# Packing three parts of every score product into one stack of 96 rows, in a kernel of token mixer, banded attention and routed experts

## The chip, the core and the metric

The kernel runs on one core of a Trainium2 chip. The metric is the device time in microseconds (us) of one execution. TensorE multiplies, ScalarE and VectorE empty its PSUM banks, GpSimd scatters rows and SP issues most transfers.

## What is computed

```python
h = token_mixer(x)                    # causal filter of 32 taps, then two 256 x 256 products, 8 sequences
q, k, v = split(layernorm(h) @ W_qkv) # 16 heads of 16, window of 64 keys
scores = einsum("bhsd,bhtd->bhst", q, k) / 4 + window_mask
h = h + (softmax(scores) @ v) @ W_out
logits = layernorm(h) @ router_w.T    # 8 experts, the best 2 of each row
out = h + sum over the 2 experts of gate * (silu(g) * u) @ w_out   # g, u = layernorm(h) @ w_in + b_in
```

All is float32. The kernel reaches it with TensorE's faster float32 format (called F32R in the code), which keeps fewer bits: it splits a number into a high part (the number cast to that format) and a low part (the rest), and adds high*high, high*low and low*high.

## The kernel before

The program runs nine turns: turn t works on the head of sequence t (filter, queries, keys, values, scores, attention) and on the tail of sequence t-1 (output product, second norm, router, scatter of rows to expert slots). Turn 0 has no tail, and turn 8 only a tail. Then the experts run over 104 tiles of 128 rows. Each engine's program is written out by hand, and semaphores tie them together; `ACT_ORDER` and `DVE_ORDER` list the order in which ScalarE and VectorE empty the PSUM banks, of which each has three in a ring (`RING`).

A sequence has 768 columns in 12 blocks of 64 queries; a block sees 128 keys. The 16 heads are two chunks of 8 (`c`, with 128 rows of queries or keys). A group `g` is one chunk for one half of the sequence, so there are four groups of six blocks, and 24 pairs of group and block. These are worked on twice:

- *Fills* (`block_scores(f)`, f = 0 to 23) compute scores from high parts alone, for the row maxima: a mask product of 512 columns, and four products of 128 columns, one for each pair of heads. VectorE takes the maxima (`row_maxima`). The moving key columns meet queries that lie in `q_blocks`, which holds each head's rows in columns of its own and zeros in the rest. SP builds it with transfers of 48 KB, one for each head (`place_queries(g)`); it has room for three groups (`SLOTS`). Fills 0 to 11 run ahead of the loop, 12 to 23 in it at the steps of `FILL_AT`.
- *Maxima* are turned by TensorE (`maxima_back(g)`), copied by ScalarE, and put by SP (`place_maxima(g)`) as two bfloat16 rows under a mask operand, so that the score product subtracts them. `MAXIMA_AT` gives the steps: group 3 at step 17, needed at step 18.
- *Score steps* (`scores(m)`, m = 0 to 23) make exact scores with four products of 512 columns: the mask with the maxima (L1047), high*high (L1051), high*low (L1052) and low*high (L1053). ScalarE takes the exponential, and `values(m-2)` multiplies by the values, from `v_a` or from its shifted copy `v_b`, which two transfers of SP fill.

`split_high` and `split_low` split the experts' input weights after the last turn, once SP has loaded them to `w_in_staged`. In the first turn GpSimd writes mask operands (`masks_late`), while VectorE writes the first norm's rows (`norm_rows`).

Of the kernel before, what the change touches and what calls it, by code (L numbers as in the profile page):

```python
# [39 lines left out]
HEAD_STEPS, TAIL_STEPS = 16, 14  # L40
# [8 lines left out]
SLOTS = 3  # L49
PARTS = 2  # L50
UNITS = SCORES // 2
EARLY_FILLS = 2 * STEPS
FILL_AT = {1: 12, 2: 13, 3: 14, 4: 15, 5: 16, 6: 17, 11: 18, 12: 19, 13: 20, 14: 21, 15: 22, 16: 23}
MAXIMA_AT = {8: 2, 17: 3}
# [8 lines left out]
             + [("query", g) for g in range(CHUNKS)] + [("key", k) for k in range(3)]  # L63
# [56 lines left out]
def token_mixer_and_attention(nc, x, wv, bv, wo_t, bo, decay_rev, w_qkv, w_out, router_t,  # L120
# [4 lines left out]
    with ExitStack() as ctx:  # L125
# [12 lines left out]
        ident_b = sb("ident_b", [P, P], BF16)  # L138
        band = sb("band", [P, BANDW])
        query_pick = sb("query_pick", [P, P], BF16)  # L140
        key_mask = sb("key_mask", [P, 2, PAIRS, P], BF16)
        query_mask = sb("query_mask", [W + PARTS, 2, P], BF16)
# [28 lines left out]
        q_split = sb("q_split", [P, CHUNKS, 2, HALF], F32R)  # L171
        k_high = sb("k_high", [P, DC, KP], F32R)
        k_low = sb("k_low", [P, DC, KP], F32R)

        q_blocks = shared["q_blocks"]
        v_a = shared["v_a"]
        v_b = shared["v_b"]
        qmask_and_max = shared["qmask_and_max"]
        neg_max = sb("neg_max", [P, CHUNKS, BLKS])
        max_rest = sb("max_rest", [P, CHUNKS, BLKS])  # L180
        max_parts = sb("max_parts", [P, CHUNKS, PARTS, BLKS], BF16)
        max_t = sb("max_t", [PARTS * BLKS, CHUNKS, P], BF16)

        probs = sb("probs", [P, 3, HC, W])[:, :, :, :]
        out_t = sb("out_t", [P, NT // 2, 4, P])
# [10 lines left out]
        rest_rows = probs.rearrange("p r h q -> p (r h q)")[:, 0:ROW]  # L196
# [34 lines left out]
        wait_for = sb("wait_for", [1, TILES])  # L231
        wait_parts = st[:, :, :].rearrange("p c s -> p (c s)")[0:1, 0:TILES * E].rearrange("p (t e) -> p t e", e=E)
        reach_sum = sb("reach_sum", [1, TILES])
        jump_sum = sb("jump_sum", [1, TILES])
        tile_start = sb("tile_start", [1, TILES])
# [13 lines left out]
        masks_ready = sem("masks_ready")  # L249
# [29 lines left out]
        k_rounded = sem("k_rounded")  # L279
        q_placed = [sem(f"q_placed_{g}") for g in range(CHUNKS)]  # L280
        v_shifted = sem("v_shifted")
        parts_ready = sem("parts_ready")
# [44 lines left out]
        N_MAX = PARTS * 16  # L327
        N_CONSTS = 10
# [11 lines left out]
        def _(sp):  # L340
# [11 lines left out]
            def turn(t):  # L352
# [7 lines left out]
                if not has_tail:  # L360
                    sp.wait_ge(heads_zeroed, SLOTS + 2)

                def place_queries(g):
                    sp.wait_ge(dve_copied, dve_has(t, "query", g))
                    for a in range(HC):
                        sp.dma_start(q_blocks[a * HD:(a + 1) * HD, g % SLOTS, :, :, a, :].rearrange(
                                         "p l j q -> p (l j) q").bitcast(F32),
                                     q_split[a * HD:(a + 1) * HD, g, :, :].rearrange(
                                         "p l (j q) -> p (l j) q", q=W).bitcast(F32)).then_inc(q_placed[g], 16)

                def place_maxima(g):
                    sp.wait_ge(act_copied, act_has(t, "maxima", g))
                    for k in range(PARTS):
                        sp.dma_start(qmask_and_max[W + k:W + k + 1, g % 2, :].rearrange("p (b s) -> p b s", s=P),
                                     max_t[k * BLKS:(k + 1) * BLKS, g, :]).then_inc(max_placed[g], 16)

                sp.wait_ge(probs_used, probs_before(t))
                sp.sem_inc(sp_passed, 1)
# [6 lines left out]

                place_maxima(0)
                place_maxima(1)
                sp.wait_ge(act_filled, filled_count(ACT_ORDER, ACT_HEAD, t, "scores", STEPS - 1))
                sp.sem_inc(sp_passed, 1)
                place_queries(3)  # L390
                place_maxima(2)
                sp.wait_ge(act_filled, filled_count(ACT_ORDER, ACT_HEAD, t, "scores", 2 * STEPS - 1))
                sp.sem_inc(sp_passed, 1)
                place_maxima(3)
                sp.sem_inc(sp_passed, 1)
# [6 lines left out]
            sp.wait_ge(probs_used, probs_before(B))  # L402
            sp.wait_ge(scattered[1], (B - 1) * N_SCATTER)
# [19 lines left out]
        def _(pool):  # L423
# [11 lines left out]
            def load_x(b):  # L435
# [7 lines left out]
            pool.memset(ident_b[:, :], 1.0).then_inc(pool_chain, 1)  # L443
            pool.memset(query_pick[:, :], 1.0).then_inc(pool_chain, 1)
            pool.memset(key_mask[:, :, :, :], 0.0).then_inc(pool_chain, 1)
            pool.wait_ge(pool_chain, 5)
            pool.affine_select(ident_b[:, :], ident_b[:, :], [[-1, P]], ALU.is_equal, 0.0, base=0,
                               channel_multiplier=1).then_inc(max_consts, 1)
            pick = query_pick[:, :].rearrange("p (a q) -> p a q", a=2)
            pool.affine_select(pick, pick, [[0, 2], [-1, W]], ALU.is_equal, 0.0, base=0,  # L450
# [5 lines left out]
            pool.wait_ge(pool_chain, 6)  # L456
            pool.affine_select(km, km, [[0, 2 * PAIRS], [-1, P]], ALU.is_ge, -BIG, base=W,
                               channel_multiplier=1).then_inc(pool_chain, 1)
            pool.wait_ge(pool_chain, 7)
# [4 lines left out]
            def masks_late():  # L464
                pool.memset(qmask_and_max[0:W, :, :], 1.0).then_inc(pool_chain, 1)
                pool.memset(query_mask[0:W, :, :], 0.0).then_inc(pool_chain, 1)
                pool.memset(ones_b[:, :], 1.0).then_inc(pool_chain, 1)
                pool.wait_ge(pool_chain, 10)
                for g in range(2):
# [178 lines left out]
        def _(dve):  # L648
# [24 lines left out]
            def turn(t):  # L673
# [121 lines left out]
                if has_tail:  # L795
                    norm_rows(h2, xn2_cols, 1, t - 1)
# [114 lines left out]
        def _(pe):  # L911
# [18 lines left out]
            def turn(t):  # L930
# [207 lines left out]
                if not has_tail:  # L1138
                    pe.wait_ge(max_consts, 3)
# [385 lines left out]
```

## Time and profile before

| | |
|---|---|
| median of 3 runs | 1209.83 us (1207.06 to 1212.68) |
| the profiled execution | 1217.81 us, its span 1216.1 us |
| TensorE busy | 1052.4 us, 87% of the span |
| VectorE, ScalarE, GpSimd busy | 630.9, 360.6, 328.9 us |
| granted TensorE clock, mean | 0.92 of 2.4 GHz |
| turns 0 to 7 | to about 819 us, 98.9 us for a middle turn |
| the tail of the last sequence, then the experts | from 819 us, and from 885 us to the end |

Busy shares are means over stages with different limits. The stage that a change touches has to be read by itself: what each engine does there, and which wait ends last. Terms below are made against the profiled execution.

### The profile page before, as it was taken

Reading aid. Unit: us, or ns where it says so; the run is one execution under the profiler, and the core shown is the slowest. Engines: PE = TensorE matmul, PEld = TensorE weight load, DVE = VectorE, ACT = ScalarE, POOL = GpSimd, SP = SyncE. Lnnn points to the kernel's source line nnn. Section 1 sums busy time; section 2 is a strip of 40 time slices with the busy share of each in tenths; the row PEclk is TensorE's granted clock in tenths of the full one; section 3 lists DMA queues with packets and bytes.
Section 4 is the critical chain, followed back from the end, with each engine's and each line's share of the span. In section 5 each row is a group of like instructions: output and inputs, shape, how many; then the busy total and the mean of one; then the engine's idle time right before and its main releaser. Section 6 shows DMA issues by size and latency. Waiting matters only on the chain. (4 is left out here: it accounts for less than half of the span.)

```text
span 1216.1 us, 23977 instructions
## 1 busy us (share of the span) xinstructions
PE 1052.4 (87%) x8061; PEld 808.9 (67%) x8125; DVE 630.9 (52%) x1655; ACT 360.6 (30%) x733; POOL 328.9 (27%) x287
## 2 busy tenths in 40 slices
PE   4688999999899899899899989985089999999990
PEld 3366776776677677678677667754067777887870
DVE  3743545365265355454536436533656666676650
ACT  4122223223232222222222323222133443443430
POOL 3400100400310310230040031031434555555541
PEclk9689989999899998998999999896589999999995
DMA  2220130140141132123114013119435566666547
GB/s 89 47 47 12 54 64 15 56 114 16 54 104 27 50 81 50 33 82 62 20 61 105 16 54 83 24 47 375 129 66 92 91 95 95 95 96 95 90 71 220
DMA packets 107058, 93.57 MB, mean 77 GB/s; under 512 B 63160, under 2 KB 100160, under 8 KB 106072
## 3 DMA queue, kind: packets, MB, share of 16 engines
q1 hardware_dynamic: 83600, 53.00, 18.1%
q0 software_dynamic: 22016, 37.85, 15.8%
q10 hardware_dynamic: 1360, 1.58, 0.4%
q8 instruction: 57, 0.93, 0.4%
q14 instruction: 25, 0.20, 0.1%
HBM read 37.28 MB, written 42.15 MB: 65 GB/s over the span
## 5 line engine op out<-in xcount | busy, mean ns | idle before, releaser
L533 POOL DMA_INDIRECT x_slots<-xn,slot_now x96 | 96.2, 1002 | 405.0 <-DVE slot_now L764 374.1
L1285 POOL DMA_INDIRECT sums<-y,rows x104 | 161.8, 1556 | 146.0 <-DVE y L1346 111.9
L587 ACT ACTIVATE probs<-act_bank 128x512 f32<-128x512 f32 x192 | 114.7, 597 | 270.6 <-PE act_bank L1053 270.6
L809 DVE TENSOR_REDUCE neg_max<-dve_bank 128x4 f32<-128x512 f32 x192 | 126.4, 689 | 131.9 <-PE dve_bank L1028 131.0
L1028 PE MATMUL dve_bank<-k_high,q_blocks 128*128 128x128 f32 x768 | 137.5, 315 | 0.0
L1051 PE MATMUL act_bank<-q_blocks,k_high 128*128 128x512 f32 x192 | 124.7, 649 | 0.0
L1028 PEld LDWEIGHTS dve_bank<-k_high,q_blocks 128*128 128x128 f32 x768 | 120.3, 199 | 5.6
L1409 PE MATMUL y_bank<-x_h_xn,prod_t 128*128 x416 | 107.9, 383 | 0.0
L1047 PE MATMUL act_bank<-qmask_and_max,query_mask 66*128 66x512 bf16 x192 | 81.9, 427 | 26.5 <-DMA qmask_and_max<-max_t 26.4
L1402 PE MATMUL in_bank<-w_in_high,rows_high 128*128 x208 | 92.6, 445 | 3.7 <-issue 3.4
L820 DVE COPY out_t<-out_bank 128x256 f32<-128x256 f32 x96 | 40.6, 423 | 103.9 <-PE out_bank L1068 103.9
L943 PE MATMUL dve_bank<-xnt,wqkv_sb 128*128 128x384 f32 (+2 forms) x256 | 87.6, 502 | 6.1 <-ACT xnt L581 6.1
L1326 DVE TENSOR_TENSOR hid<-in_bank,biases 128x512 f32<-128x512 f32 x104 | 71.9, 692 | 38.7 <-PE in_bank L1402 38.5
L1402 PE MATMUL in_bank<-w_in_high,rows_low 128*128 x208 | 83.6, 402 | 0.0
L1402 PE MATMUL in_bank<-w_in_low,rows_high 128*128 x208 | 83.4, 401 | 0.0
L1053 PE MATMUL act_bank<-q_blocks,k_low 128*128 128x512 f32 x192 | 83.1, 433 | 0.0
L1052 PE MATMUL act_bank<-q_blocks,k_high 128*128 128x512 f32 x192 | 83.1, 433 | 0.0
L1346 DVE SCALAR_TENSOR_TENSOR y<-biases,rows,y_bank 128x256 f32<-128x256 f32 x104 | 50.0, 480 | 58.4 <-PE y_bank L1409 58.4
L1305 ACT COPY prod_t<-turn_bank 128x256 f32<-128x256 f32 x104 | 38.7, 373 | 138.4 <-PE turn_bank L1428 138.4
L943 PEld LDWEIGHTS dve_bank<-xnt,wqkv_sb 128*128 128x128 f32 x256 | 49.2, 195 | 43.4 <-issue 18.0
L1409 PEld LDWEIGHTS y_bank<-x_h_xn,prod_t 128*128 128x128 f32 x416 | 71.8, 193 | 5.6
L1386 PE MATMUL row_bank<-ident,rows 128*128 128x128 f32 x208 | 40.9, 279 | 34.4 <-DMA rows<-x_slots 34.1
(189 smaller groups left out, 1739.4 us busy)
## 6 DMA issues: line engine op xcount, KB each, us to landing
rows<-x_slots SPq DMA_DIRECT2D x104, 129.0 KB, 2.5
q_blocks<-q_split SPq DMA_DIRECT2D x256, 48.0 KB, 2.4
sums<-h_kept SPq DMA_DIRECT2D x8, 768.0 KB, 3.7
out<-sums SPq DMA_DIRECT2D x8, 736.0 KB
x_h_xn<-in_x POOLq DMA_DIRECT2D x8, 640.0 KB, 5.0
w_in_staged<-in_w_in_t SPq DMA_DIRECT2D x1, 4096.0 KB, 21.5
v_b<-v_a SPq DMA_DIRECT2D x8, 408.0 KB, 3.9
v_b<-v_a SPq DMA_DIRECT2D x8, 340.0 KB, 5.2
```

What stands on the lines that cost most here:

```text
L533: pool.indirect_dma_start(out=x_slots, out_offset=bass.IndirectOffsetOnAxis(ap=slot_now[:, k, i:i + 1], axis=0), in_=xn2[:, i, :], in_offs ...
L587: act.activation(probs[:, m % 3, :, :], bank.rearrange("p (h q) -> p h q", h=HC), ACT.Exp).then_inc(act_copied, 1)
L809: dve.tensor_reduce(neg_max[:, g, j * PAIRS:(j + 1) * PAIRS], bank.rearrange("p (a k) -> p a k", a=PAIRS), AX.X, ALU.max, negate=True).the ...
L943: last = pe.matmul(out, stationary(c), moving(c), start=(c == 0), stop=(c == DC - 1))
L1028: last = pe.matmul(bk[:, pair * P:(pair + 1) * P], q_blocks[:, g % SLOTS, 0, j, 2 * pair:2 * pair + 2, :].rearrange("p a q -> p (a q)"), k ...
L1047: pe.matmul(bk, query_mask[:, min(n, 1), :], qmask_and_max[:, g % 2, j * HC * W:(j + 1) * HC * W], start=True, stop=False)
L1051: pe.matmul(bk, k_high[:, c, keys], queries[0], start=False, stop=False)
L1052: pe.matmul(bk, k_high[:, c, keys], queries[1], start=False, stop=False)
L1053: pe.matmul(bk, k_low[:, c, keys], queries[0], start=False, stop=True).then_inc(act_filled, 1)
L1285: pool.indirect_dma_start(out=sums, out_offset=bass.IndirectOffsetOnAxis(ap=rows[:, k, D + 1:D + 2].bitcast(mybir.dt.uint32), axis=0), in_ ...
L1402: last = pe.matmul(in_bank[:, k % 2, :], r[:, k % 2, c, :], w[:, c, bass.ds(e, 1), :], start=(n == 0), stop=(n == len(parts) - 1))
L1409: last = pe.matmul(y_bank[:, k % 2, 0:D], prod_t[:, k % 2, c, :], w_out_sb[:, c, bass.ds(e, 1), :], start=(c == 0), stop=(c == DC - 1))
```

## The change

Queries, keys and maxima are laid out otherwise, and three of the four products of a score step become one with more rows.

A pair of heads has 32 rows. For each pair the key operand `k_stack` holds 96 rows: of every head row the low part and twice the high part. The query operand `q_stack` holds high, high and low. One product over the 96 rows adds low*high, high*high and high*low. Row 96 of `k_stack` is all ones, and row 96 of `q_stack` takes the maxima, in one part. A score step is then one mask product of 512 columns, and four products of 128 columns over 97 rows. A fill uses the same stacks without row 96. ScalarE writes the high part twice in one instruction (768 columns for 384 before); VectorE subtracts as before.

SP builds both stacks: `place_keys(c)` is new, four transfers of 32 rows x 9,216 bytes to 96 rows x 3,072 bytes, for each of two chunks; a transfer of `place_queries` has 48 rows for 32 (72 KB for 48 KB). All four groups have room, and SP waits for no score step any more. Keys are now projected ahead of queries. Fills 12 to 23 stand at steps 0 to 11, and the maxima of groups 2 and 3 at steps 7 and 13 (8 and 17 before). The three VectorE instructions that split a group's maxima are gone. The expert weights' staging area now overlaps `q_split` and `k_split`, which are free once both stacks are placed, so SP issues that load in the last turn. The wait for the scatters' end moves from the end of VectorE's turn to just ahead of the second norm's rows.

```diff
-FILL_AT = {1: 12, 2: 13, 3: 14, 4: 15, 5: 16, 6: 17, 11: 18, 12: 19, 13: 20, 14: 21, 15: 22, 16: 23}
-MAXIMA_AT = {8: 2, 17: 3}
+FILL_AT = {m: EARLY_FILLS + m for m in range(2 * STEPS)}
+MAXIMA_AT = {7: 2, 13: 3}
...
+                def place_keys(c):
+                    sp.wait_ge(dve_copied, dve_has(t, "key", 2 * c + 1))
+                    for pair in range(PAIRS):
+                        sp.dma_start(k_stack[0:PACK, c, pair, W:KP].bitcast(F32),
+                                     k_split[2 * HD * pair:2 * HD * (pair + 1), c, :, :].bitcast(F32)
+                                     ).then_inc(k_placed[c], 16)
...
                     for a in range(HC):
-                        sp.dma_start(q_blocks[a * HD:(a + 1) * HD, g % SLOTS, :, :, a, :].rearrange(
-                                         "p l j q -> p (l j) q").bitcast(F32),
-                                     q_split[a * HD:(a + 1) * HD, g, :, :].rearrange(
-                                         "p l (j q) -> p (l j) q", q=W).bitcast(F32)).then_inc(q_placed[g], 16)
+                        row = PACK // 2 * (a % 2)
+                        sp.dma_start(q_stack[row:row + PACK // 2, g, :, a // 2, a % 2, :].bitcast(F32),
+                                     q_split[a * HD:(a + 1) * HD, g, :, :].bitcast(F32)).then_inc(q_placed[g], 16)
...
-            sp.wait_ge(probs_used, probs_before(B))
-            sp.wait_ge(scattered[1], (B - 1) * N_SCATTER)
+            for c in range(DC):
+                sp.wait_ge(k_placed[c], B * N_KEYS)
+            for g in range(CHUNKS):
+                sp.wait_ge(q_placed[g], B * N_PLACE)
             sp.dma_start(shared["w_in"], w_in_t.rearrange("(c p) e n -> p c e n", p=P)).then_inc(w_in_loaded, 16)
...
             def masks_late():
-                pool.memset(qmask_and_max[0:W, :, :], 1.0).then_inc(pool_chain, 1)
...
-                for g in range(2):
-                    im = qmask_and_max[0:W, g, :].rearrange("p (j q) -> p j q", q=W)
-                    pool.affine_select(im, im, [[0, STEPS * HC], [-1, W]], ALU.is_equal, 0.0, base=0,
-                                       channel_multiplier=1).then_inc(masks_ready, 1)
...
                 def scores(m):
...
                     bk = act_open("scores", m)
-                    pe.matmul(bk, query_mask[:, min(n, 1), :], qmask_and_max[:, g % 2, j * HC * W:(j + 1) * HC * W],
-                              start=True, stop=False)
-                    keys = slice(n * W, n * W + P)
-                    queries = [q_blocks[:, g % SLOTS, part, j, :, :].rearrange("p a q -> p (a q)") for part in range(2)]
-                    pe.matmul(bk, k_high[:, c, keys], queries[0], start=False, stop=False)
-                    pe.matmul(bk, k_high[:, c, keys], queries[1], start=False, stop=False)
-                    pe.matmul(bk, k_low[:, c, keys], queries[0], start=False, stop=True).then_inc(act_filled, 1)
+                    pe.matmul(bk, query_mask[:, min(n, 1), :], query_pick[:, :, :].rearrange("p a q -> p (a q)"),
+                              start=True, stop=False, skip_group_check=True)
+                    for pair in range(PAIRS):
+                        last = pe.matmul(bk[:, pair * P:(pair + 1) * P], k_stack[0:PACK + 1, c, pair, n * W:n * W + P],
+                                         q_stack[0:PACK + 1, g, j, pair, :, :].rearrange("p a q -> p (a q)"),
+                                         start=False, stop=(pair == PAIRS - 1), skip_group_check=True)
+                    last.then_inc(act_filled, 1)
```

On TensorE, the end of the step after which the last group's maxima are turned reads so before (step 17; L1068 is `values`, L1038 the turn of the maxima, and the last row begins step 18, which needs them):

```order
L1047 MATMUL act_bank<-qmask_and_max,query_mask 128x512
L1051 MATMUL act_bank<-q_blocks,k_high 128x512
L1052 MATMUL act_bank<-q_blocks,k_high 128x512
L1053 MATMUL act_bank<-q_blocks,k_low 128x512
L1068 MATMUL out_bank<-probs,v_a 17x64 x8
L1038 MATMUL act_bank<-ident_b,max_parts 48x128
L1047 MATMUL act_bank<-qmask_and_max,query_mask 128x512
```

and so now (step 13; L1046 is `values`, L1017 the turn, and the last rows begin step 14):

```order
L1057 MATMUL dve_bank<-ident,out_t 128x128 x4
L1025 MATMUL act_bank<-query_pick,query_mask 128x512
L1028 MATMUL act_bank<-q_stack,k_stack 128x128 x4
L1046 MATMUL out_bank<-probs,v_a 17x64 x8
L1017 MATMUL act_bank<-ident,neg_max 24x128
L1025 MATMUL act_bank<-query_pick,query_mask 128x512
L1028 MATMUL act_bank<-q_stack,k_stack 128x128 x4
```

Four products of 512 columns became one of 512 and four of 128, and four more steps now stand between the turn of the last maxima and step 18.

In SP's queue, the part from the second turn's start to the last query group reads so before (L366 is `place_queries`, L374 `place_maxima`):

```order
L356 DMA sums<-h_kept 128x6x256
L366 DMA q_blocks<-q_split 16x12x64 x16
L382 DMA v_b<-v_a 64x1632
L383 DMA v_b<-v_a 64x1360
L366 DMA q_blocks<-q_split 16x12x64 x8
L374 DMA qmask_and_max<-max_t 1x24x128 x4
```

and so now (L358 is `place_keys`, L366 `place_queries`, L371 `place_maxima`):

```order
L348 DMA sums<-h_kept 128x6x256
L358 DMA k_stack<-k_split 96x1x768 x8
L366 DMA q_stack<-q_split 48x6x64 x16
L380 DMA v_b<-v_a 64x1632
L381 DMA v_b<-v_a 64x1360
L366 DMA q_stack<-q_split 48x6x64 x8
L371 DMA q_stack<-max_t 1x24x128
```

The eight transfers of keys stand ahead of all queries, and the first group's maxima behind 24 query transfers of one and a half times the size, as they stood behind 24 before.

## Rows read from the trace of the kernel before

**Rows 1.** Busy time by stage of a middle turn; granted clock, DMA share and GB/s last.
```profile
422.83:457.86 35.03, 33.87 (x170) 27.12 (x170) 18.46 (x53) 10.94 (x21) 8.27 (x8) 1.00 0.32 81
457.86:470.00 12.14, 11.75 (x86) 11.12 (x86) 8.48 (x18) 1.41 (x4) 0.00 (x0) 0.91 0.49 99
470.00:521.70 51.70, 47.49 (x574) 32.52 (x581) 21.86 (x77) 14.93 (x27) 9.50 (x11) 0.92 0.12 31
```

**Rows 2.** Waits over the whole run: total us, times, longest.
```profile
PE act_bank L1047 <- DMA qmask_and_max<-max_t: 26.4, 9, 3.0
```

**Rows 3.** TensorE in time, one plain score step: start us, us, instruction.
```profile
415.27 0.39 PE L1047 MATMUL act_bank<-qmask_and_max,query_mask 66*128 66x512 bf16 x1
...
416.28 0.42 PE L1068 MATMUL out_bank<-probs,v_a 128*17 128x64 f32 x16
416.63 0.39 PE L1047 MATMUL act_bank<-qmask_and_max,query_mask 66*128 66x512 bf16 x1
```

**Rows 4.** TensorE in time, the turn's first twelve fills.
```profile
457.86 0.74 PE L1028 MATMUL dve_bank<-k_high,q_blocks 128*128 128x128 f32 x4
...
459.07 0.39 PE L1025 MATMUL dve_bank<-key_mask,query_pick 128*128 128x512 bf16 x1
...
459.70 0.39 PE L1025 MATMUL dve_bank<-key_mask,query_pick 128*128 128x512 bf16 x1
```

**Rows 5.** TensorE in time, steps 17 to 20 of the turn before.
```profile
406.39 0.23 PE L1038 MATMUL act_bank<-ident_b,max_parts 128*48 128x128 bf16 x1
409.68 0.48 PE L1047 MATMUL act_bank<-qmask_and_max,query_mask 66*128 66x512 bf16 x1 [3.05 <-DMA qmask_and_max<-max_t]
...
413.91 0.39 PE L1047 MATMUL act_bank<-qmask_and_max,query_mask 66*128 66x512 bf16 x1
```

**Rows 6.** SP's queue in time: issue of transfers, start us, us, count last.
```profile
406.95 1.50 SPq L374 DMA_DIRECT2D qmask_and_max<-max_t  x2
...
450.03 5.16 SPq L366 DMA_DIRECT2D q_blocks<-q_split  x8
...
457.31 0.52 SPq L382 DMA_DIRECT2D v_b<-v_a  x1
...
458.51 7.67 SPq L366 DMA_DIRECT2D q_blocks<-q_split  x8
```

**Rows 7.** Stretches with one kind of transfer; the last two columns are DMA share, GB/s.
```profile
458.50:460.50 2.00, 2.00 (x18) 1.92 (x17) 1.86 (x3) 0.25 (x1) 0.00 (x0) 1.00 1.00 199
442.00:444.00 2.00, 2.00 (x8) 1.21 (x7) 1.81 (x12) 0.72 (x2) 0.01 (x1) 1.00 1.02 334
450.03:455.19 5.16, 5.16 (x25) 4.55 (x24) 3.33 (x8) 1.74 (x4) 0.16 (x1) 1.00 0.46 75
```

**Rows 8.** Transfers by line: count, KB each, median us from issue to landing.
```profile
q_blocks<-q_split SPq DMA_DIRECT2D x256, 48.0 KB, 2.4
...
w_in_staged<-in_w_in_t SPq DMA_DIRECT2D x1, 4096.0 KB, 21.5
```

**Rows 9.** TensorE in time, the query and key products.
```profile
440.89 10.59 PE L943 MATMUL dve_bank<-xnt,wqkv_sb 128*128 128x384 f32 x32 [0.78 <-ACT xnt L581]
```

**Rows 10.** Groups of instructions: busy us, mean ns of one; idle before.
```profile
L607 ACT ACTIVATE q_split<-dve_bank 128x384 fp32r<-128x384 f32 x32 | 15.7, 491 | 35.3 <-PE dve_bank L943 35.3
```

**Rows 11.** VectorE and GpSimd in time, first turn; the last row is a middle turn.
```profile
28.72 14.91 DVE L706 TENSOR_SCALAR x_h_xn<-x_h_xn,moments,rstd 128x256 f32<-128x256 f32 x6 [1.49 <-POOL rstd L503]
...
35.91 6.19 POOL L471 TENSOR_SCALAR_AFFINE_SELECT qmask_and_max<-qmask_and_max 64x3072 bf16<-64x3072 bf16 x2
...
436.88 2.28 DVE L706 TENSOR_SCALAR x_h_xn<-x_h_xn,moments,rstd 128x256 f32<-128x256 f32 x6 [1.49 <-POOL rstd L503]
```

**Rows 12.** TensorE, ScalarE and VectorE in time, the last turn's tail.
```profile
837.30 5.29 PE L943 MATMUL out_bank<-rt_sb,st 128*128 128x8 f32 x24 [0.68 <-ACT st L581]
...
845.11 2.94 ACT L568 CAST w_in_high<-w_in_staged 128x1024 fp32r<-128x1024 f32 x3 [7.86 <-DMA w_in_staged<-in_w_in_t]
...
849.60 0.20 DVE L717 COPY logits<-out_bank 128x48 f32<-128x48 f32 x1
```

More of the change, by code:

```diff
@@ L62 @@
 DVE_ORDER = ([("h", k) for k in range(3)] + [("proj", k) for k in range(3)]
-             + [("query", g) for g in range(CHUNKS)] + [("key", k) for k in range(3)]
+             + [("key", k) for k in range(CHUNKS)] + [("query", g) for g in range(CHUNKS)]
              + [("max", f) for f in range(EARLY_FILLS)])
@@ L170, in token_mixer_and_attention @@
         xnt = sb("xnt", [P, DC, SP_])
[L171 to L175, printed above, removed]
+        q_split = shared["q_split"]
+        k_split = shared["k_split"]
+        q_stack = shared["q_stack"]
+        k_stack = shared["k_stack"]
         v_a = shared["v_a"]
         v_b = shared["v_b"]
-        qmask_and_max = shared["qmask_and_max"]
+        probs = shared["probs"]
+        out_t = shared["out_t"]
         neg_max = sb("neg_max", [P, CHUNKS, BLKS])
[L180 to L185, printed above, removed]
+        max_t = sb("max_t", [BLKS, CHUNKS, P], F32R)
         recip = sb("recip", [P, 2, H])
@@ L591, in maxima @@
                     bank = fill("maxima", g)
[L592 removed]
+                    act.copy(max_t[:, g, :], bank[0:BLKS, 0:P]).then_inc(act_copied, 1)
                 if has_head:
@@ L596, in turn @@
                 if not has_tail:
-                    for r in range(SLOTS - 1):
-                        act.copy(q_blocks[:, r, :, :, :, :].rearrange("p l j a q -> p (l j a q)"),
-                                 zero[:, 0:1].to_broadcast([P, 2 * HC * HALF])).then_inc(heads_zeroed, 1)
+                    act.wait_ge(ident_ready, 1)
+                    act.copy(k_stack[PACK:PACK + 1, :, :, :].rearrange("p c a s -> p (c a s)"),
+                             ident[PACK:PACK + 1, PACK:PACK + 1].to_broadcast([1, DC * PAIRS * KP])).then_inc(heads_zeroed, 1)
                 if has_tail:
@@ L649, in _ @@
             dve.memset(x_sb[96:P, NT - 1, :], 0.0).then_inc(tail_zeroed, 1)
+            dve.memset(k_stack[0:PACK, :, :, 0:W].bitcast(F32), 0.0).then_inc(heads_zeroed, 1)
             dve.wait_ge(small_in, 32)
@@ L784, in turn @@
                 if has_head:
+                    for k in range(CHUNKS):
+                        c, half = divmod(k, 2)
+                        cols = slice(half * HALF, (half + 1) * HALF)
+                        bank = fill("key", k)
+                        dve.wait_ge(k_rounded, t * CHUNKS + k + 1)
+                        dve.tensor_tensor(k_split[:, c, 0, cols], bank[:, 0:HALF], k_split[:, c, 1, cols],
+                                          ALU.subtract).then_inc(dve_copied, 1)
                     for g in range(CHUNKS):
@@ L954, in project_keys @@
                 def project_keys():
-                    def weight(c, m):
-                        return wqkv_sb[:, c, D + m * P:D + (m + 1) * P]
-                    for k in range(3):
-                        bk = dve_open("key", k)
-                        if k < 2:
-                            last = product(bk[:, 0:512], lambda c: weight(c, k), lambda c: xnt[:, c, 0:512])
-                        else:
-                            for m in range(2):
-                                last = product(bk[:, m * 256:(m + 1) * 256], lambda c: weight(c, m),
-                                               lambda c: xnt[:, c, 512:SP_])
+                    for k in range(CHUNKS):
+                        m, half = divmod(k, 2)
+                        last = product(dve_open("key", k)[:, 0:HALF], lambda c: wqkv_sb[:, c, D + m * P:D + (m + 1) * P],
+                                       lambda c: xnt[:, c, half * HALF:(half + 1) * HALF])
                         last.then_inc(dve_filled, 1)
```

195 lines of the change are left out of this document (91 added, 104 removed).

## The prediction

> **What bounds the kernel now.** I read first how a middle turn splits into stages: products, norms and projections take 35.03 us, the first twelve fills 12.14, and the loop of 24 score steps 51.70 [rows 1]. In the loop TensorE is busy for 47.49 us, VectorE for 21.86 and ScalarE for 14.93, so TensorE sets the pace there, but for what it waits for. The table of waits names that: the maxima's transfer held it nine times, 26.4 us in all [rows 2]. Then I followed TensorE through one plain step, one fill and one such wait, SP's queue through the head of a turn, and last the two ends of the program, where the change touches other engines.
>
> **The score step.** A plain step runs from 415.27 to 416.63, 1.36 us; its value products begin at 416.28 and take the last 0.35, so the four score products cost 1.01 us [rows 3]. The new form, a mask product of 512 columns and four F32R products of 128, is in the trace already: it is a fill, and one takes 0.63 us (459.07 to 459.70) [rows 4]. Rows of contraction (97 for 128) change nothing that these rows show. That is 0.38 us a step and 9.1 a turn. ScalarE does not take the place of TensorE: it was busy 14.93 us, and the loop would still last 38. A bound above: if time went by columns alone, 1,024 of 2,048 leave 0.51 us, a gain of 0.50 a step; below: none, if the shape were slower in this place.
>
> The Trainium skill (TensorE: Matmul & The Clock Gate, Back-to-back issue gap) gives about 81 ns for a weight load with a product of 128 columns in a sustained stream. By it (my estimate) the step would cost 0.54 us with its mask at 0.21, and the sum would fall by another 17 us; the fill's rows say 0.63, and I keep to them.
>
> **The wait for the last maxima.** They are turned at 406.39, and step 18 begins at 409.68 after 3.05 us of idle; it and the next step then need 4.23 us (409.68 to 413.91) where two plain ones take 2.72, 1.5 more [rows 5]. Now four steps stand between the turn and the use, 4 x (0.63 + 0.35) = 3.9 us and more with what else is there, and one transfer is issued for two (the pair took 1.50 us on SP [rows 6], so 0.75 goes): the chain of 3.29 shrinks to some 2.5. Saved: 26.4 / 9 + 1.5, about 4.5 a turn. Loop together: 13.6 a turn, 109 us in eight turns.
>
> **The stacks.** This is what the change adds, and no row shows it. The projections begin at 440.89 and make eight results in 10.59 us, 1.32 each [rows 9]. Two keys are done by 443.5; ScalarE's copy of 768 columns is under twice the 0.49 us of 384 [rows 10], and VectorE's subtraction follows, so SP can issue the first keys near 445. Eight transfers bring 2.36 MB. The nearest row is the pair of value shifts, which also go from SBUF to SBUF with half of the partitions or fewer at one end: 199 GB/s with the DMA engines full [rows 7], 11.9 us. With DRAM at one end the engines moved 334 GB/s [rows 7], 7.1 us. I take the first. Movement began about 1 us after an issue, so the keys are through at 458; the queries stand behind them in the same queue. SP runs about two transfers ahead when bytes pile up, and then needs 0.65 us each (8 in 5.16) [rows 6]: the last of group 0 is issued at 461.3 and lands 2.4 us later [rows 8], at 463.6, where TensorE wanted to begin at 457.86 [rows 4]. Behind it come group 1 (5.2 us), the shifts (1.2) and group 2, which takes 7.67 right behind them [rows 6], then the first maxima at 476 and their landing 2 us on, 478. The score loop, which began at 470.00, needs these: it slips by about 8 us. With the faster rate SP's own issues set it: group 0 lands at 457.7, the maxima near 471, a slip of 1.3. I take 6.5, near the slow end, since the destination spreads over 96 partitions: 52 us in eight turns. Fills 12 and later need group 2 after that point, so they wait for nothing more; group 3 and the later maxima have whole steps of room.
>
> The Trainium skill (SBUF — State Buffer, The DMA port swizzle) speaks against the stacks: 32 partitions reach only 8 of 16 ports, as 64 do, for about 218 GB/s. By that (my estimate) the keys take 10.8 us, the slip is some 7, and the result 1141. The 199 GB/s of rows 7, from half of the partitions, agrees.
>
> **The two ends.** In turn 0 the six instructions of the first norm's rows take 14.91 us, in a middle turn 2.28; GpSimd's two selects on the mask operand run from 35.91 for 6.19 us beside them [rows 11]. These selects and the memset ahead of them are gone. Of the 12.6 us I take 9, since GpSimd's smaller constants stay; bounds 0 and 12.6. At the other end the router's products finish at 842.59, but VectorE copies logits only at 849.60, because the weight splits ahead of them in its order wait for a load, which lands at about 845 [rows 12]. That load takes 21.5 us [rows 8]; issued at step 13, it has eleven steps and the tail's first 18 us. Saved 7.0, down to 0 if it crowds other loads.
>
> **At nothing.** The three split instructions of VectorE per group: the loop waits for SP now. The wait for the scatters ahead of the second norm's rows: it blocks these rows and the first maxima behind them, but comes some 30 us into a head of 35.03 [rows 1], later than the old place at the turn's end; if scatters last beyond that, each us costs one per turn.
>
> **The sum.** 109 - 52 + 9 + 7 = 73 us. The profiled execution took 1217.81 us, which gives 1145. It lies 8.0 above the median of the runs, 1209.83, so I forecast 1137.
>
> **Rivals.**
> *The stacks stay hidden.* If the keys move at the 334 GB/s of rows 7, the slip is 1.3 for 6.5: 42 us less, 1095. For it: 96 partitions at one end. Against: the shifts ran with full engines and no faster than 199.
> *The stacks make it slower.* The keys' source has 32 partitions, half of the shifts' 64. If the rate halves with them, to 100 GB/s, the keys take 23.6 us and the slip is 19: 8 x 19 = 152 against 125 saved, 1237. It decides from a slip of 15.6, which is 20.5 us for the keys, 115 GB/s. Against it: query transfers leave just 16 partitions, and moved 75 GB/s with the engines 0.46 busy [rows 7], so 163 if full.
> *The last maxima still come late,* because ScalarE and SP reach them later than before. Then the 4.5 us a turn stay: 36 more, 1173. Against it: the order gives the chain 3.9 us, where it had none.
> *The change has no effect,* since VectorE or ScalarE takes TensorE's place in the loop: 1209. Their 21.86 and 14.93 us of 51.70 speak against it.
>
> **How the numbers follow.** The forecast (keys at 180 to 230 GB/s, 1115 to 1160): 0.5. Hidden stacks (1080 to 1115): 0.22. Late maxima, or stacks slower by some us (1160 to 1200): 0.18. Slower by the stacks: 0.06. No effect: 0.02. The rest, 0.02, lies below 1080. The range, 1090 to 1175, reaches halfway into both neighbours. Half a per cent, about 6 us, is what a measurement of this kernel can tell from no change: faster 0.92, same 0.02, slower 0.06.
>
> **What would show it.** Right: a plain step near 0.98 us; no wait for maxima at step 18; fills that begin some 5 us late behind `k_stack` or `q_stack` transfers, and a wait for the first group's maxima; norm rows of the first turn under 6 us; logits copied as soon as the router is done. Wrong: keys landing within 7 us of their first issue, or later than 18; a plain step above 1.2 us; SP needing more than 0.8 us for a query transfer of 48 rows; waits of TensorE for VectorE in steps 0 to 11.

## The result and the profile after

The changed kernel takes 1329.12 us (median of 4 runs, 1323.94 to 1334.75) where the kernel before, run beside it, takes 1211.26: a ratio of 1.0979, interval 1.0922 to 1.1035, so 9.8% slower. The forecast was 1137. Of the experiments below, one run each of e4 (1343.27 us), e9 (1159.12) and e10 (1320.74) lay over 1.5% above the fastest of its kernel, and the ratios leave such runs out.

Two lines of the page of the changed kernel: TensorE's busy time, and the clock granted to it in 40 slices, in tenths.

```profile
PE 1175.0 (88%) x8221; PEld 977.3 (73%) x8317; DVE 614.0 (46%) x1565; ACT 384.1 (29%) x741; POOL 318.4 (24%) x282
...
PEclk9758955975995696598579556956757999999996
```

TensorE has fewer columns to multiply, yet it is busy for longer. In each turn, three to four slices long, one or two of them stand at 5 or 6: near half of the clock. The stages of a middle turn, cut as in [rows 1] (head, fills with the router's products, loop), say where; the columns are the same, the granted clock third from the end.

```profile
355.19:394.91 39.72, 34.11 (x171) 27.13 (x169) 18.63 (x54) 14.55 (x23) 11.77 (x12) 1.00 0.53 136
394.91:413.98 19.07, 18.96 (x84) 17.94 (x87) 8.29 (x12) 0.51 (x2) 0.00 (x0) 0.52 0.74 129
413.98:469.27 55.29, 54.16 (x594) 45.59 (x604) 21.16 (x71) 15.06 (x27) 5.99 (x6) 0.64 0.05 17
```

Against [rows 1] the head is longer by 4.69 us, the fills by 6.93 and the loop by 3.59, where 13.6 less had been forecast. The head kept its clock; the fills ran at 0.52 for 0.91, the loop at 0.64 for 0.92. The granted clock has two levels, 2.4 GHz and half of it, so the time at the lower one is twice what is missing from 1: 2 x 0.48 x 19.07 + 2 x 0.36 x 55.29 = 58 us of a turn, against 2 x 0.09 x 12.14 + 2 x 0.08 x 51.70 = 10 before.

TensorE in time: first a plain step late in the turn before, then the first fills of this one.

```profile
345.16 0.42 PE L1046 MATMUL out_bank<-probs,v_a 128*17 128x64 f32 x16
345.51 0.39 PE L1025 MATMUL act_bank<-query_pick,query_mask 128*128 128x512 bf16 x1
...
346.22 0.42 PE L1046 MATMUL out_bank<-probs,v_b 128*17 128x64 f32 x16
...
395.02 0.77 PE L1008 MATMUL dve_bank<-k_stack,q_stack 96*128 96x128 f32 x4 [4.56 <-issue]
395.61 0.64 PE L1004 MATMUL dve_bank<-key_mask,query_pick 128*128 128x512 bf16 x1
...
396.79 0.65 PE L1004 MATMUL dve_bank<-key_mask,query_pick 128*128 128x512 bf16 x1
```

A plain step at the upper level takes 1.06 us (345.16 to 346.22), near the 0.98 forecast and well under the 1.36 of [rows 3]. But the first fill comes after 4.56 us of idle time, and the fills behind it take 1.18 us each (395.61 to 396.79) where [rows 4] show 0.63. The row gives "issue" as what ended the wait, so the profile has no event for it there; what was late stands in SP's queue (start, us, count):

```profile
377.78 9.12 SPq L358 DMA_DIRECT2D k_stack<-k_split  x8
386.94 11.05 SPq L366 DMA_DIRECT2D q_stack<-q_split  x16
...
406.73 0.82 SPq L371 DMA_DIRECT2D q_stack<-max_t  x1
```

Eight key transfers leave by 386.90, and the queries of two groups by 397.99; group 0, half of them, had to land. The first maxima were issued at 406.73, in time for the loop at 413.98. In all eight turns the clock fell in this wait or within 0.6 us behind it.

VectorE in time at the two ends: the norm rows of the first turn,

```profile
27.63 2.87 DVE L697 TENSOR_SCALAR x_h_xn<-x_h_xn,moments,rstd 128x256 f32<-128x256 f32 x6 [1.49 <-POOL rstd L488]
```

and of the tail the second norm's rows and the copy of the logits:

```profile
960.91 2.03 DVE L697 TENSOR_SCALAR xn<-h_kept,moments,rstd 128x256 f32<-128x256 f32 x6 [9.39 <-DMA x_slots<-xn,slot_now]
...
970.53 0.21 DVE L702 COPY logits<-out_bank 128x48 f32<-128x48 f32 x1 [0.91 <-PE out_bank L928]
```

The first turn's norm rows take 2.87 us for 14.91 [rows 11]. In the tail the logits are copied 0.04 us after the router's last product (965.20 + 5.29), as forecast; but the rows ahead of them waited 9.39 us for the scatters of the last turn, where 1.48 us of waiting for GpSimd had stood before.

In seven of the eight turns the clock came back near the last step of the loop that carries a fill. In the middle turn cut above that fill begins at 449.21 and ends near 450.5, and the plain steps behind it run at the upper level from 453.62 on:

```profile
449.00:452.00 3.00, 3.00 (x36) 2.55 (x26) 1.12 (x2) 0.55 (x2) 0.00 (x0) 0.50 0.00 0
452.00:455.00 3.00, 3.00 (x41) 2.44 (x33) 1.11 (x3) 1.17 (x3) 0.00 (x0) 0.73 0.00 0
456.00:464.00 8.00, 8.00 (x162) 6.58 (x162) 2.89 (x11) 3.99 (x7) 2.70 (x3) 1.00 0.12 39
```

Last, the one turn in which the clock stayed down to the end: its steps 0 to 11 and what leads to them, its plain steps, the filter products of the next turn, and what follows.

```profile
736.80:790.00 53.20, 53.18 (x340) 47.06 (x348) 21.36 (x59) 7.59 (x15) 0.00 (x0) 0.50 0.27 48
790.00:821.80 31.80, 31.09 (x338) 24.96 (x342) 8.22 (x25) 8.03 (x14) 9.26 (x11) 0.50 0.10 35
821.90:826.00 4.10, 4.10 (x20) 4.10 (x19) 0.68 (x2) 0.59 (x1) 2.67 (x3) 0.54 0.33 120
826.00:830.00 4.00, 4.00 (x25) 3.69 (x25) 0.69 (x1) 1.17 (x2) 0.00 (x0) 1.00 0.04 13
```

For 85 us TensorE was busy almost without a gap, and the clock did not come back. It came back during the 4 us of filter products, 160 columns each.

### The profile page after: what moved, and what is told of

Its sections match the earlier page's. It is cut to its first block and busy times, and to the rows that moved or that the text cites. A ratio compares the mean times of both kernels' runs of the same rounds, so it can differ in the third digit from the quotient of the medians.

```text
span 1333.2 us, 24276 instructions
## 1 busy us (share of the span) xinstructions
PE 1175.0 (88%) x8221; PEld 977.3 (73%) x8317; DVE 614.0 (46%) x1565; ACT 384.1 (29%) x741; POOL 318.4 (24%) x282
## 5 line engine op out<-in xcount | busy, mean ns | idle before, releaser
L1008 PE MATMUL dve_bank<-k_stack,q_stack 96*128 96x128 f32 x768 | 240.6, 475 | 37.8 <-issue 31.7
L798 DVE TENSOR_REDUCE neg_max<-dve_bank 128x4 f32<-128x512 f32 x192 | 132.8, 692 | 252.8 <-PE dve_bank L1008 252.8
L1008 PEld LDWEIGHTS dve_bank<-k_stack,q_stack 96*128 96x128 f32 x768 | 208.2, 331 | 17.5
L1028 PE MATMUL act_bank<-q_stack,k_stack 97*128 97x128 f32 x768 | 209.5, 413 | 0.0
L1028 PEld LDWEIGHTS act_bank<-q_stack,k_stack 97*128 97x128 f32 x768 | 175.7, 281 | 14.6
L928 PE MATMUL dve_bank<-xnt,wqkv_sb 128*128 128x384 f32 x256 | 87.0, 499 | 6.1 <-ACT xnt L568 6.1
L1025 PE MATMUL act_bank<-query_pick,query_mask 128*128 128x512 bf16 x160 | 90.6, 566 | 0.0
L1004 PE MATMUL dve_bank<-key_mask,query_pick 128*128 128x512 bf16 x129 | 82.0, 636 | 0.0
```

What stands on the lines that cost most here:

```text
L798: dve.tensor_reduce(neg_max[:, g, j * PAIRS:(j + 1) * PAIRS], bank.rearrange("p (a k) -> p a k", a=PAIRS), AX.X, ALU.max, negate=True).the ...
L928: last = pe.matmul(out, stationary(c), moving(c), start=(c == 0), stop=(c == DC - 1))
L1004: pe.matmul(bk, query_pick[:, 0:2, :].rearrange("p a q -> p (a q)"), key_mask[:, min(n, 1), :, :].rearrange("p a k -> p (a k)"), start=Tru ...
L1008: last = pe.matmul(bk[:, pair * P:(pair + 1) * P], q_stack[0:PACK, g, j, pair, :, :].rearrange("p a q -> p (a q)"), k_stack[0:PACK, c, pai ...
L1025: pe.matmul(bk, query_mask[:, min(n, 1), :], query_pick[:, :, :].rearrange("p a q -> p (a q)"), start=True, stop=False, skip_group_check=True)
L1028: last = pe.matmul(bk[:, pair * P:(pair + 1) * P], k_stack[0:PACK + 1, c, pair, n * W:n * W + P], q_stack[0:PACK + 1, g, j, pair, :, :].re ...
```

## The experiments

Theory A: the 4.56 us of idle time ahead of the first fill let the clock fall, and the packed fills and steps (one product of 512 columns, then four of 128, each behind a weight load of its own) do not bring it back, as two of the old score steps, of 2,048 columns each, did within 4.23 us ([rows 5]). Rival B: the transfers, the wait itself or slow products of 96 rows are the cost. Rival C: any such wait costs this much, whatever follows it.

Medians, ratio to the kernel before run beside each (interval in brackets), and one middle turn of each, cut as above (us, granted clock); the last column is worked out as above, from the fills and the loop:

| | us | ratio | head | fills, router | loop | us at the lower level |
|---|---|---|---|---|---|---|
| before | 1211 to 1219 | 1 | 35.03 | 12.14, 0.91 | 51.70, 0.92 | 10 |
| after | 1329.12 | 1.098 [1.092, 1.104] | 39.72 | 19.07, 0.52 | 55.29, 0.64 | 58 |
| e1_dense_wait | 1321.01 | 1.084 [1.079, 1.089] | 35.22 | 22.91, 0.72 | 56.16, 0.63 | 54 |
| e2_dense_both | 1197.18 | 0.983 [0.978, 0.987] | 35.21 | 17.79, 0.95 | 42.38, 0.94 | 7 |
| e3_before_idle | 1398.12 | 1.148 [1.141, 1.154] | 49.99 | 20.04, 0.50 | 51.94, 0.91 | 29 |
| e4_two_masks (one run) | 1323.11 | - | 39.99 | 24.36, 0.50 | 51.71, 0.87 | 38 |
| e5_dense_loop | 1228.55 | 1.013 [1.007, 1.019] | 39.49 | 19.41, 0.51 | 42.50, 0.94 | 24 |
| e6_rows_128 | 1321.99 | 1.090 [1.073, 1.106] | 39.64 | 19.63, 0.50 | 55.97, 0.63 | 61 |
| e7_order, fourth / sixth turn | 1200.34 | 0.990 [0.985, 0.994] | 35.00 | 17.91, 0.81 / 14.69, 1.00 | 39.23, 1.00 / 57.55, 0.70 | 7 / 35 |
| e8_order_rank | 1283.51 | 1.058 [1.045, 1.071] | 35.00 | 16.27, 0.90 | 58.11, 0.68 | 40 |
| e9_best | 1139.48 | 0.937 [0.933, 0.941] | 35.21 | 16.93, 0.90 | 39.17, 1.00 | 3 |
| e10_order_alone | 1283.50 | 1.056 [1.048, 1.063] | 35.31 | 18.87, 0.67 | 51.79, 0.69 | 45 |
| e11_before_idle_short | 1301.55 | 1.072 [1.067, 1.078] | 39.23 | 20.04, 0.50 | 52.24, 0.90 | 30 |
| e12_late_load | 1145.78 | 0.943 [0.936, 0.951] | | | | |

**Dense products in the wait, and ahead of the loop.** e1 has the first of these edits, e5 the second, e2 both (the code is shortened):

```diff
 def block_scores(f):
+    bk = dve_open("max", f)
+    for _ in range(20 if f == 0 else 0):
+        pe.matmul(bk, query_pick..., key_mask..., start=True, stop=True)
     if j == 0:
         pe.wait_ge(k_placed[c], ...); pe.wait_ge(q_placed[g], ...)
...
 def scores(m):
+    bk = act_open("scores", m)
+    for _ in range(12 if m == 0 else 0):
+        pe.matmul(bk, query_mask..., query_pick..., start=True, stop=True)
     if j == 0:
         pe.wait_ge(max_placed[g], ...)
```

> The changed kernel, with 20 mask products of 512 columns in each turn's wait for the first stacks (the bank they write is written anew by the first fill), so that TensorE does not stand idle there for 4.6 us. Theory A (the idle time lets the clock fall to the lower level, and the packed fills and steps, one product of 512 columns and four of 128 behind a weight load each, do not bring it back for some 57 us of a turn): the first twelve fills run at the upper level, 0.63 us each for 1.20, and at least 8 x 7 = 55 us come back, 1275; if the clock also holds through the router's products and steps 0 to 11, some 8 x 26, 1120. Rival B (the stacks' transfers and the idle time they cause are the cost, or 96-row products are slow by themselves): fills stay at 1.20 us, 1329.

> As e1_dense_wait, and 12 mask products more ahead of the first score step, behind the router's products of 8 columns. Theory A: the clock is at the upper level in the fills and again from the first steps on, 1329 less about 8 x 25 = 1130. If the packed steps lose a clock that they have been given, the time is near that of e1. Rival B: 1329 plus 8 x 5 = 1370.

> The changed kernel with only the 12 mask products ahead of the first score step, none in the wait for the stacks: e2_dense_both less its other half. Theory A (a stretch of dense products brings the clock back, and the packed steps keep what they are given): the fills stay at the lower level, 12 x 0.57 = 7 us a turn more than e2, the loop runs at the upper one: 1197 + 55 = 1250. If the loop's clock in e2 came from the products in the wait: near 1330.

e1 alone gained little, and its trace says why. TensorE in time, the last fill of group 0 and the first of group 1:

```profile
171.28 0.75 PE L1012 MATMUL dve_bank<-k_stack,q_stack 96*128 96x128 f32 x4
174.12 1.30 PE L1012 MATMUL dve_bank<-k_stack,q_stack 96*128 96x128 f32 x4 [2.09 <-DMA q_stack<-q_split]
175.23 0.65 PE L1008 MATMUL dve_bank<-key_mask,query_pick 128*128 128x512 bf16 x1
```

The six fills of group 0 now ran at 0.63 us; but the queries of group 1 were late in their turn, 2.09 us, and the products behind that wait take 1.30 us for 0.75 again. So e1 tells only that the wait had moved. e2 has the same second wait, 1.6 to 2.9 us long. In three turns the clock stayed up through it and fell only in the router's products; in the last four it fell in the wait or within 1.4 us behind it. In every turn it was down when the 12 mask products began, and up by the end of the first score step. Four stretches of one of the three turns: fills, the router's products of 8 columns, the 12 mask products, the loop.

```profile
246.00:255.00 9.00, 7.22 (x57) 6.81 (x58) 6.48 (x11) 0.25 (x1) 0.00 (x0) 1.00 0.85 162
256.00:259.00 3.00, 2.90 (x21) 2.86 (x22) 0.32 (x2) 0.26 (x1) 0.00 (x0) 0.71 0.65 102
259.10:263.90 4.80, 4.77 (x12) 1.73 (x12) 0.46 (x3) 0.24 (x1) 0.00 (x0) 0.50 0.63 97
263.90:301.40 37.50, 36.38 (x593) 31.12 (x601) 20.17 (x68) 14.80 (x26) 5.97 (x6) 1.00 0.09 27
```

The clock fell in the router's products (0.71), with TensorE busy for 2.90 of 3.00 us, so a wait is not the only thing that takes it; the 12 dense ones ran at 0.50, and behind them the loop holds 1.00 from its first step to its last: the packed steps keep a clock that they are given, as long as no wait comes between them (e8 below). At 1197 us e2 still misses its 1130. e5, without the products in the wait, has the stacks' wait and fills at the lower level as the changed kernel has, and the loop at the upper one, as expected, and lies 21 us below the 1250 named. Rival B falls as the main cost: the transfers are the same in all of these, the stacks' wait stands in e5 as it was, and 12 products more in each turn make the changed kernel 100 us faster.

**More work in the mix itself, and rows.** e4 issues every mask product twice. e6 runs the score products over 128 rows, of which 31 hold zeros (the lines that write the zeros are left out here):

```diff
-    k_stack[0:PACK + 1, c, pair, n * W:n * W + P], q_stack[0:PACK + 1, g, j, pair, :, :]
+    k_stack[:, c, pair, n * W:n * W + P],          q_stack[:, g, j, pair, :, :]
```

> The changed kernel with the mask product of every fill and every score step issued twice (the second writes the bank anew, so the result is the same): 48 x 8 products of 512 columns more, 82 us at the upper level. Theory A in the form that the packed mix is what keeps the clock down: it comes back in the fills or early in the loop, 1329 + 82 - 8 x 25 = 1210, faster with more work. Rivals B and C: 1329 + 82 to 125, 1410 to 1455.

> The changed kernel with the score products over all 128 rows for 97; the 31 more hold zeros, and the result is the same. Rival R (products of 97 rows leave a part of TensorE idle, and that is why the clock does not come back): the low stretch ends early in the loop, 1329 - 8 x 18 = 1185. Theory A: rows count for nothing, the low stretch stays at 55 to 61 us, 1329.

e6 changes nothing; its lower stretch, the first fill to step 11 or so:

```profile
400.40:461.00 60.60, 60.52 (x417) 53.17 (x417) 23.61 (x64) 9.22 (x18) 0.00 (x0) 0.50 0.24 42
```

The rows of the score products are not the cause; the fills kept their 96 in e6. e4 lies between the two expectations: 384 products more, and its one run that counts (1323.11) is no slower than the fastest of the changed kernel (1323.94), since a turn has 38 us at the lower level for 58. The denser mix brings the clock back, but only some steps into the loop, not in the fills.

**The old form with the same wait.** Counter increments hold TensorE back ahead of the first fill of the kernel before, 100 of them in e3 (some 14.8 us of idle time, where 5 had been expected), 30 in e11 (4.06 us):

```diff
+                for _ in range(30):
+                    pe.sem_inc(spare, 1)
                 for f in range(EARLY_FILLS):
                     block_scores(f)
```

> The kernel before, with TensorE held back by 100 counter increments of its own (some 5 us) ahead of each turn's first fill; nothing else is changed, and no transfer is added. Theory A: the old steps, of 2,048 dense columns, bring the clock back within about 7 us, as they do after the wait for the last maxima; 1210 plus 8 x (5 + 4) = 1280. Rival C (any idle time of 4.6 us costs some 57 us at the lower level, whatever follows): 1210 plus 8 x 30 = 1450.

> As e3_before_idle, with 30 counter increments for 100: an idle time like the changed kernel's (some 4.6 us) ahead of the first fill of the kernel before. Theory A: the clock falls, the old fills do not bring it back either, the old dense score steps do, some 24 us after the products begin again as in e3: 4.6 + 7.6 us a turn, 1215 + 8 x 12 = 1312, against 57 us at the lower level in the changed kernel. If a short idle time costs nothing in the old form: 1215 + 37 = 1252.

The stages of a turn of e11, and of its loop the first 3.35 us and the next 3.10:

```profile
348.28:387.51 39.23, 34.11 (x171) 27.14 (x169) 18.45 (x53) 11.83 (x22) 8.58 (x8) 0.99 0.38 94
387.51:407.55 20.04, 19.94 (x84) 18.54 (x87) 9.27 (x18) 0.52 (x2) 0.00 (x0) 0.50 0.12 21
407.55:459.79 52.24, 48.09 (x574) 32.61 (x580) 21.86 (x77) 14.93 (x27) 10.06 (x11) 0.90 0.12 32
407.55:410.90 3.35, 3.35 (x10) 2.09 (x9) 0.62 (x3) 0.84 (x2) 0.00 (x0) 0.50 0.01 2
410.90:414.00 3.10, 3.10 (x32) 2.36 (x33) 0.85 (x2) 1.19 (x2) 0.00 (x0) 0.98 0.00 0
```

The old fills, which have 128 rows, do not bring the clock back either: 20.04 us for 12.14. The first dense score steps do, within 3.35 us, and the loop is as long as before. So the wait costs (1301.55 - 1213.11) / 8 = 11 us a turn in the old form, in which 4.06 are the wait: Rival C, with its 30 us, falls, and so does "a wait costs its length". e3 cost 22.4 a turn for 14.8 of idle time: the same 7 to 8 us on top. In the packed form the low clock lasts through most of the loop as well.

**The order of the transfers.** e7 sends keys and queries of group 0 first, puts all router products between the fills of group 0 and group 1, and fills the waits; e8 gives ranks at step 9; e9 moves the loop's fills two steps later; e10 is e9 without its mask products; e12 is e9 with the old place of the load. The diff is that of e9, shortened, without the router's products and the mask products:

```diff
-                place_keys(0); place_keys(1); place_queries(0); place_queries(1)
+                place_keys(0); place_queries(0); place_keys(1); place_queries(1)
...
-                place_queries(2); place_maxima(0); place_queries(3)
+                place_maxima(0); place_queries(2); place_queries(3)
...
-FILL_AT = {m: EARLY_FILLS + m for m in range(2 * STEPS)}
-MAXIMA_AT = {7: 2, 13: 3}
-RANK_AT = 16
+FILL_AT = {m + 2: EARLY_FILLS + m for m in range(2 * STEPS)}
+MAXIMA_AT = {0: 1, 9: 2, 14: 3}
+RANK_AT = 9
```

> The changed kernel with SP's transfers as keys and queries of group 0, then keys and queries of group 1, the first maxima ahead of the third group's queries; on TensorE all router products stand between the fills of group 0 and those of group 1, the second maxima are turned behind step 0, and mask products fill the waits (4 ahead of group 0, 16 ahead of group 1, 6 ahead of the loop). If the slip that is left in e2 comes from the order in which one queue brings the stacks, the first fill no longer waits (4.5 us a turn) and the loop begins some 5 us earlier: 1197 - 8 x 5 to 9 = 1125 to 1157. If the bytes alone set it (20 us for keys and two groups), the wait moves to group 1 and little is gained: 1185 to 1200.

> As e7_order, with the ranks of tokens (and so the scatters of rows) at step 9 of the loop for 16. In the changed kernel the last turn's norm rows waited 9.4 us for the scatters. If that is a wait of the last turn alone, 8 to 12 us less than e7; if something else is late there, no change.

In e7 the second to fifth turns came out as hoped (92.1 to 92.7 us), the next two at 107 to 108: there the queries of group 2 were late for the fill in step 0. e8 has this in every turn but the first. Its step 0 in time:

```profile
269.69 0.38 PE L1031 MATMUL act_bank<-query_pick,query_mask 128*128 128x512 bf16 x1
269.72 0.74 PE L1034 MATMUL act_bank<-q_stack,k_stack 97*128 97x128 f32 x4
272.80 0.38 PE L1007 MATMUL dve_bank<-key_mask,query_pick 128*128 128x512 bf16 x1 [2.34 <-DMA q_stack<-q_split]
...
273.57 1.31 PE L1034 MATMUL act_bank<-q_stack,k_stack 97*128 97x128 f32 x4
```

2.34 us of idle time inside the packed stretch, and the products behind it are at 1.31 us for 0.74; that loop took 58.11 us at 0.68. So e7 and e8 missed their forecasts, in the main by that wait: 1200 us for 1125 to 1157, and for e8 83 us more than e7 where 8 to 12 less had been expected. The ranks, though, did what was expected. VectorE's norm rows in the tail, in e7

```profile
825.99 2.03 DVE L696 TENSOR_SCALAR xn<-h_kept,moments,rstd 128x256 f32<-128x256 f32 x6 [9.90 <-DMA x_slots<-xn,slot_now]
```

and in e8, where GpSimd is waited for again and no scatter:

```profile
902.34 2.03 DVE L696 TENSOR_SCALAR xn<-h_kept,moments,rstd 128x256 f32<-128x256 f32 x6 [1.93 <-POOL rstd L497]
```

> As e8_order_rank, with the fills of the loop two steps later (steps 2 to 13, maxima turned at 9 and 14), since in e8 the one at step 0 waited 2.34 us for the third group's queries and the clock fell there for 37 us; 6, 18 and 6 mask products in the waits. Theory A: with no idle time over 2 us ahead of or inside the packed stretch, the clock falls only in the router's products, in every turn as in turns 1 to 4 of e7 (92.2 us each): 8 x 92 + 430 = 1150 to 1165, and 8 us less from the earlier ranks. If the packed steps lose the clock by themselves now and then, 1200 to 1280 as e7 and e8.

> As e9_best without any of its mask products: the same order of transfers, router products, fills and maxima. Theory A: the wait for group 1's stacks (some 5 us) is idle again, behind the router's products of 8 columns, the clock falls there and does not come back for most of the loop: e9 plus 8 x 15 to 25, 1270 to 1350. If the order alone is the cure, as e9.

The stages of a middle turn of e9:

```profile
292.23:327.44 35.21, 34.05 (x171) 27.30 (x171) 18.63 (x54) 13.74 (x22) 5.72 (x5) 1.00 0.42 100
327.44:344.37 16.93, 16.66 (x108) 12.53 (x107) 6.69 (x11) 1.06 (x3) 0.00 (x0) 0.90 0.79 158
344.37:383.54 39.17, 37.84 (x602) 31.81 (x612) 21.57 (x73) 15.18 (x28) 12.00 (x13) 1.00 0.28 66
```

And TensorE in time in e10, the first fill of group 1:

```profile
381.11 1.31 PE L1011 MATMUL dve_bank<-k_stack,q_stack 96*128 96x128 f32 x4 [5.04 <-DMA q_stack<-q_split]
```

e9 beats both kernels, 0.937 of the kernel before. Its loop takes 39.17 us, all at the upper level. e10 has the same order without the 30 mask products a turn, the wait for group 1 left idle, 5 us: the loop runs at 0.69, 51.79 us, and the kernel takes some 140 us more. The order is not the cure; the clock is. But e10 does not show that the wait took the clock. In this turn the router's products end at 375.87, the granted clock is 0.50 from 375.80 on, and the wait begins at 376.07; in five of the seven turns with a router the clock was down before the wait began.

> e9_best with the load of the expert weights back at its old place behind the last turn's products. The prediction gave the staging 7 us. With the earlier ranks the scatters no longer hide it: the logits' copy waits for the weight splits again, 1139 + 5 to 8. If it is worth nothing, 1139.

TensorE in time, the first product of the tail's ranks, in e12

```profile
787.90 0.20 PE L1090 MATMUL dve_bank<-chosen,before 128*128 128x48 bf16 x1 [7.76 <-DVE chosen L733]
```

and in e9:

```profile
775.91 0.20 PE L1088 MATMUL dve_bank<-chosen,before 128*128 128x48 bf16 x1 [4.41 <-DVE chosen L731]
```

The wait ahead of this product is 3.35 us longer with the load at its old place. The times, 1145.78 (1139.89 to 1154.06) against 1139.48, do not settle more than that, and that the median lies in the expected 5 to 8 us is luck. In the profiled run of e12 (1150.99) the clock fell in the second turn's loop, 2.1 us behind a wait of 1.22 us, and stayed at the lower level for 24 us. e9 waited 1.48 us at the same place and kept its clock, so its cure is not a safe one.

## Why the prediction was wrong

**The score step** is the step that failed for the most part. Its price was right at the upper clock: 1.06 us for a plain step, 0.63 for a fill. The 0.54 worked out from the Trainium skill (TensorE: Matmul & The Clock Gate, Back-to-back issue gap) did not show. But the rows that it rests on [rows 3, 4] lie in stretches at the upper level, and the step did not ask whether the new form would run there. In the changed kernel 40 of the loop's 55 us did not: the loop took 55.29 us for the 38.1 forecast (51.70 - 13.6), 17.19 us a turn too much. With the clock up, the loop of e9 takes 39.17 us, six mask products among them.

**The wait for the last maxima** is gone, as forecast: the table of waits has no row for them any more, so the rival of late maxima falls too.

**The stacks** failed as well. What the step says of transfers was about right: the first fill 4.56 us late (5.7 said), the keys done some 13 us after their first issue (the last is issued near 385.8 and the median to landing is 5.0 us), 0.69 us per query transfer. But it priced the wait at its own length. TensorE's clock falls in it or just behind it, and the fills behind it do not raise it: 4.69 us of wait and 6.93 in the fills, 5.1 more than the 6.5 allowed. Together with the loop that is 22.3 us a turn, 178 of the 192 by which the forecast missed. So the slower kernel is not the rival of slow stacks come true: the transfers came as forecast, and no rival named the clock.

How much of the loop's 17.19 us is due to the wait stays open, for the router's products, which stand between the fills and the loop, see the clock fall too. They do so in the kernel before, in all seven turns that have them (once it fell just behind them). In the turn of [rows 1] the clock falls at 467.87, among these products, and the loop begins at the lower level, at 0.50:

```profile
470.00:473.40 3.40, 3.40 (x9) 1.99 (x10) 0.62 (x3) 0.84 (x2) 0.00 (x0) 0.50 0.01 2
```

There the dense steps raise it again, by 474.70. The packed loop has no such steps, so it would likely have begun at the lower level with the stacks hidden as well; no run has the packed form with neither the wait nor added dense products. e11 shows the wait without the packed form, 11 us a turn; e9 shows the packed form with its waits filled, at the price of 30 mask products a turn. The rows that could have told it stood in the prediction: [rows 5] show two steps that take 1.5 us more behind a wait, and this was counted as a gain to come, not as a price to pay elsewhere, and the 0.91 and 0.92 of [rows 1] were not asked about.

The Trainium skill (TensorE: Matmul & The Clock Gate, HAM oscillation — how this bites in real kernels) describes how such a fall comes about, in a product loop whose waits for transfers make each next tile start at the lower clock. The trace agrees: 4.56 us idle, then 0.52. But here the lower clock outlasted the start: in one turn TensorE was busy for 85 us behind the wait and stayed at 0.50.

**The two ends.** The first turn's norm rows gained more than was said (2.87 us for 5.9). In the tail 7 us were won at the logits and 7.9 lost at the scatters (9.39 against 1.48), which **At nothing** had hidden behind a head that the last turn does not have. With earlier ranks the wait is gone (e8), and the staging is then worth 3.4 us at the first product of the ranks (e12).

**The sum** holds for a kernel with the same products and no idle wait: 98.87 - 13.6 + 6.5 = 91.8 us a turn forecast, 91.31 in e9, though e9 has another order, so part of that agreement is chance (no slip of 6.5, but 30 mask products a turn).

What stays open: which property of the packed mix keeps the clock down. It is not the rows of the score products (e6), and a second mask product shortens the stretch (e4). The clock mostly came back where the steps with a fill end, so the fills, set side by side at steps 0 to 11 by this change, may matter as much as the packed step; spreading them as before, a form with longer products, or fewer weight loads for the same columns were not tried.

## What to carry to other kernels

A wait put ahead of TensorE can cost more than its length: also what the lower clock takes from the work behind it, here mostly up to the next dense products. Look at the granted clock of the stretch that a duration is taken from, and ask whether the new mix will be given the same. If a change makes products shorter and adds a wait, first fill the wait with products that cost nothing there, and check with the granted clock by stage, not with busy time: here TensorE was 88% busy in the slow kernel and 89% in the fast one. Check every turn: in e1 the clock fell in each second wait of 1.6 to 2.1 us or within 1.5 us behind it, in e2 three such waits left it up, and e12 lost it behind 1.22 us.

## What the runs showed of the hardware

Not expected: TensorE busy for 85 us without a gap worth naming, at the lower of its two levels (1.2 GHz) throughout; and the same instructions at the upper one (2.4 GHz) for whole turns once 12 to 18 products of 512 columns had run ahead of them. The clock also falls in the router's products of 8 columns, without a wait: in e2 (0.71 over 3 us) and in the kernel before. In four of e9's seven turns with a router it falls in these products or within 0.9 us of their end, and the 18 mask products behind them bring it back.
